# Self-attention scores of a head pair as separate matmuls on the two 64-row halves of TensorE's array

### Which function is being tuned?

```python
q = _apply_rope(proj(WQ_w, WQ_b), cos, sin)
k = _apply_rope(proj(WK_w, WK_b), cos, sin)
scores = jnp.einsum('bhqd,bhkd->bhqk', q, k) / jnp.sqrt(jnp.asarray(D_K, x.dtype))
causal = jnp.tril(jnp.ones((T, T), dtype=bool))
scores = jnp.where(causal[None, None, :, :], scores, -jnp.inf)
attn = jax.nn.softmax(scores, axis=-1)
out = jnp.einsum('bhqk,bhkd->bhqd', attn, v)
...
x = x + _L0_attn_ref(_layernorm(x, axis=-1), ...)
x = x + _L0_xattn_ref(_layernorm(x, axis=-1), ctx_1024, ctx_1024, fside_BxS2_0, ...)
x = x + _L0_ffn_ref(_layernorm(x, axis=-1), ...)
```

### What was edited?

Keys and queries of the pair's first head now lie at partitions 0 to 47 and those of the second at 64 to 111, each with three rows for the maximum behind them. Each head has its own matmul on its 64-row half of the array and its own bank; the zero blocks of the queries are gone. The mask is added by two matmuls per head, one for each 64 rows of the mask, each with a stationary operand `pick` of 64 rows. The score banks for the maxima are filled two at a time, after a wait for one more drained bank. A batch's operands come in four loads where there were three.

```diff
 def load_self_operands(sp, scr, stacks, b, s):
-    sp.dma_start(stacks.kb[s][0:2 * PROWS, :, :],
-                 scr["ks_self"][:, :, :, toks].rearrange("e r n t -> (e r) n t")).then_inc(stacks.loaded[s], 16)
     for par in range(2):
-        sp.dma_start(stacks.qb[s][PROWS * par:PROWS * (par + 1), par, :, :],
-                     scr["qs_self"][DK * par:DK * (par + 1), :, :, toks].rearrange("d r n t -> (d r) n t"))\
-          .then_inc(stacks.loaded[s], 16)
+        for dst, src in ((stacks.kb[s], scr["ks_self"]), (stacks.qb[s], scr["qs_self"])):
+            sp.dma_start(dst[HALF * par:HALF * par + PROWS, :, :],
+                         src[DK * par:DK * (par + 1), :, :, toks].rearrange("d r n t -> (d r) n t"))\
+              .then_inc(stacks.loaded[s], 16)
...
-                    dve.tensor_copy(mask[:, i, :, :], mask32[:, i, :].unsqueeze(1).broadcast_to([P, 4, P]))
+                    dve.tensor_copy(mask[:, i, :, :, :],
+                                    mask32[:, i, :, :].unsqueeze(2).broadcast_to([P, 2, 4, P]))
+                dve.tensor_copy(pick[:], pick32[:])
...
                 def scores_rows(use, r, s, a, wait):
-                    par, qt, gj, cnt = self_banks()[a]
                     if wait:
-                        pe.wait_ge(drained, use - 2)
-                    keys = (qt + 1) * P
-                    rows = slice(0, 2 * PROWS)
+                        pe.wait_ge(drained, use - 1)
+                    _, qt, gj, cnt = self_banks()[a]
+                    keys, banks = (qt + 1) * P, (ring[r], ring[(r + 1) % 3])
                     for n in range(cnt):
-                        pe.matmul(ring[r][:, n * keys:(n + 1) * keys],
-                                  qb[s][rows, par, gj + n, qt * P:(qt + 1) * P],
-                                  kb[s][rows, gj + n, 0:keys],
-                                  start=(n == 0), stop=False, skip_group_check=True)
-                    out = ring[r][:].rearrange("p (n k) -> p n k", n=cnt)[:, :, qt * P:keys]
-                    pe.matmul(out, identb[:], mask[:, 0, 0:cnt, :], start=False, stop=True,
-                              skip_group_check=True).then_inc(filled, 1)
+                        for par in range(2):
+                            pe.matmul(banks[par][:, n * keys:(n + 1) * keys],
+                                      qb[s][half(par, PROWS), gj + n, qt * P:(qt + 1) * P],
+                                      kb[s][half(par, PROWS), gj + n, 0:keys],
+                                      start=(n == 0), stop=False, skip_group_check=True)
+                    for h in range(2):
+                        for par in range(2):
+                            out = banks[par][:].rearrange("p (n k) -> p n k", n=cnt)
+                            mm = pe.matmul(out[:, :, qt * P + HALF * h:keys], pick[half(par), h, :],
+                                           mask[half(par), 0, h, 0:cnt, HALF * h:P],
+                                           start=False, stop=(h == 1), skip_group_check=True)
+                            if h == 1:
+                                mm.then_inc(filled, 1)
...
-                        rows = slice(0, 2 * (PROWS + MP))
                         for j in range(2):
-                            pe.matmul(S[:, u % 2, j, 0:2 * w],
-                                      kb[s][rows, 2 * g + j, kt * P:(kt + 1) * P],
-                                      qb[s][rows, :, 2 * g + j, kt * P:T],
-                                      start=True, stop=False, skip_group_check=True)
-                            mm = pe.matmul(
-                                S[:, u % 2, j, 0:2 * w].rearrange("p (c q) -> p c q", c=2)[:, :, 0:P],
-                                identb[:], mask[:, 1, 0:2, :], start=False, stop=True,
-                                skip_group_check=True)
+                            for par in range(2):
+                                rows = half(par, PROWS + MP)
+                                pe.matmul(S[:, u % 2, par, j * w:(j + 1) * w],
+                                          kb[s][rows, 2 * g + j, kt * P:(kt + 1) * P],
+                                          qb[s][rows, 2 * g + j, kt * P:T],
+                                          start=(j == 0), stop=False, skip_group_check=True)
+                        for h in range(2):
+                            for par in range(2):
+                                out = S[:, u % 2, par, 0:2 * w].rearrange("p (j q) -> p j q", j=2)
+                                mm = pe.matmul(out[:, :, 0:HALF * (h + 1)], pick[half(par), h, :],
+                                               mask[half(par), 1, h, 0:2, 0:HALF * (h + 1)],
+                                               start=False, stop=(h == 1), skip_group_check=True)
                         mm.then_inc(scored, 1)
```

More of the change, by code:

```diff
@@ L334, in norm_tensor, with self_projection_stage @@
     mm.then_inc(nm.turned, 1)
-def self_projection_stage(nc, io, scr, banks, x, xn, xnT, v_all, bo, U, stacks, operands, mask,
+def self_projection_stage(nc, io, scr, banks, x, xn, xnT, v_all, bo, U, stacks, operands, mask, pick,
                           ident, identb, context):
@@ L350, in self_projection_stage @@
         rest = [sb(f"rest{n}", [D, CK]) for n in "qk"]
-        mask32 = sb("mask32", [P, 2, P])
+        mask32, pick32 = sb("mask32", [P, 2, 2, P]), sb("pick32", [P, 2, P])
         nm = Norm(nc, ctx, "p_n_")
@@ L376, in _ @@
                 sp.dma_start(mask32[:], io["masks"]).then_inc(masks_in, 16)
+                sp.dma_start(pick32[:], io["pick"]).then_inc(masks_in, 16)
                 context.load_first(sp, io)
@@ L451, in _ @@
                 norm_vector(dve, nm, x, xn, 1)
-                dve.wait_ge(masks_in, 16)
+                dve.wait_ge(masks_in, 32)
                 for i in range(2):
-                    dve.tensor_copy(mask[:, i, :, :], mask32[:, i, :].unsqueeze(1).broadcast_to([P, 4, P]))
+                    dve.tensor_copy(mask[:, i, :, :, :],
+                                    mask32[:, i, :, :].unsqueeze(2).broadcast_to([P, 2, 4, P]))
+                dve.tensor_copy(pick[:], pick32[:])
                 dve.wait_ge(cst_in, 16)
@@ L583, in over_pairs, with self_attention_stage @@
     batch(B - 1, 1, B // 2 - 1, False, True)
-def self_attention_stage(nc, io, scr, ring, S4, U, x, v_all, bo, stacks, operands, mask, next_stacks,
-                         ident, identb, context, next_norm):
+def self_attention_stage(nc, io, scr, ring, S4, U, x, v_all, bo, stacks, operands, mask, pick,
+                         next_stacks, ident, identb, context, next_norm):
     with ExitStack() as ctx:
@@ L610, in self_attention_stage @@
         MC = 2 * GJ * MP
-        NL = 3
+        NL = 4
         def base(b, first):
@@ L632, in maxima_rows @@
                     for par in range(2):
-                        row = 2 * PROWS + MP * par
-                        sp.dma_start(qb[s][row:row + MP, par, :, :].rearrange("p j q -> p (j q)"),
+                        row = HALF * par + PROWS
+                        sp.dma_start(qb[s][row:row + MP, :, :].rearrange("p j q -> p (j q)"),
                                      mrows[MC * par:MC * (par + 1), :]).then_inc(m_in[s], 16)
@@ L667, in _, with half @@
             def _(pe):
+                def half(par, rows=HALF):
+                    return slice(HALF * par, HALF * par + rows)
                 def scores_rows(use, r, s, a, wait):
-                    par, qt, gj, cnt = self_banks()[a]
                     if wait:
-                        pe.wait_ge(drained, use - 2)
-                    keys = (qt + 1) * P
-                    rows = slice(0, 2 * PROWS)
+                        pe.wait_ge(drained, use - 1)
+                    _, qt, gj, cnt = self_banks()[a]
+                    keys, banks = (qt + 1) * P, (ring[r], ring[(r + 1) % 3])
                     for n in range(cnt):
-                        pe.matmul(ring[r][:, n * keys:(n + 1) * keys],
-                                  qb[s][rows, par, gj + n, qt * P:(qt + 1) * P],
-                                  kb[s][rows, gj + n, 0:keys],
-                                  start=(n == 0), stop=False, skip_group_check=True)
-                    out = ring[r][:].rearrange("p (n k) -> p n k", n=cnt)[:, :, qt * P:keys]
-                    pe.matmul(out, identb[:], mask[:, 0, 0:cnt, :], start=False, stop=True,
-                              skip_group_check=True).then_inc(filled, 1)
+                        for par in range(2):
[11 more added lines that the diff above has]
+                                mm.then_inc(filled, 1)
                 def turn_maxima(use, r, nsplit):
@@ L701, in values @@
                                            vv[s][:, kt, 4 * g + t, :],
-                                           probs[:, u % 4, j, par * w:(par + 1) * w],
+                                           probs[:, u % 4, par, j * w:(j + 1) * w],
```

(31 more changed lines are left out.)

### What does the profiler show before the change?

The page is one execution under the profiler, slowest core; times in us unless marked ns, Lnnn a source line. Parts: engine busy times, 40 slices in busy tenths (PEclk is TensorE's granted clock), DMA queues, the critical chain, the costliest instruction groups (busy, mean ns, idle before and its releaser), DMA issues. The chain is left out here.

```text
span 1039.9 us, 25944 instructions
## 1 busy us (share of the span) xinstructions
PE 934.9 (90%) x8720; PEld 463.0 (45%) x8720; DVE 829.6 (80%) x1930; ACT 595.3 (57%) x697; POOL 160.4 (15%) x231
## 2 busy tenths in 40 slices
PE   2749999999389999999999999999999997999998
PEld 1324555555123333333333333333333333888887
DVE  7945667665589999999999999999999953655554
ACT  2414444445316667777777777777777786422221
POOL 7555223333100000000000000000000002300000
PEclk9979999999659999999999999999999997899999
DMA  5361666667753223241423132413232200000000
GB/s 159 124 194 46 231 233 226 230 233 244 194 195 88 40 40 78 41 77 39 77 39 77 39 75 40 77 38 73 42 68 47 40 2 1 1 11 1 10 10 10
DMA packets 55049, 90.68 MB, mean 87 GB/s; under 512 B 8288, under 2 KB 39264, under 8 KB 54616
## 3 DMA queue, kind: packets, MB, share of 16 engines
q1 hardware_dynamic: 55000, 90.04, 33.1%
HBM read 50.46 MB, written 37.98 MB: 85 GB/s over the span
## 5 line engine op out<-in xcount | busy, mean ns | idle before, releaser
L1298 DVE TENSOR_REDUCE x_pmax<-ring 128x1 f32<-128x400 f32 (+1 forms) x1024 | 516.5, 567 | 18.7 <-PE ring L1143 10.8
L1260 ACT ACTIVATE x_probs<-S 128x1024 f32<-128x1024 f32 (+1 forms) x416 | 423.6, 1026 | 159.3 <-PE S L1187 153.7
L1143 PE MATMUL ring<-x_k,x_q 51*128 51x400 bf16 (+1 forms) x1024 | 240.1, 345 | 28.5 <-DMA x_v<-scr_v 11.0
L1163 PE MATMUL U<-x_probs,x_v 128*9 128x256 f32 (+1 forms) x3328 | 258.9, 383 | 0.5 <-ACT x_u L1251 0.3
L1187 PE MATMUL S<-x_q,x_k 54*128 54x256 bf16 (+1 forms) x1664 | 165.2, 277 | 1.0 <-ACT x_probs L1260 0.8
L1143 PEld LDWEIGHTS ring<-x_k,x_q 51*128 51x128 bf16 x1024 | 85.6, 94 | 127.5 <-DVE x_pmax L1298 89.3
L1187 PEld LDWEIGHTS S<-x_q,x_k 54*128 54x128 bf16 (+1 forms) x1664 | 49.3, 96 | 162.9 <-issue 93.0
L791 ACT ACTIVATE s_probs<-S 128x1024 f32<-128x1024 f32 x64 | 51.6, 811 | 80.1 <-PE S L731 78.9
L1508 ACT ACTIVATE e_silu<-S 128x512 f32<-128x512 f32 x64 | 38.3, 598 | 100.9 <-PE S L1443 100.9
L1274 POOL TENSOR_TENSOR x_mparts<-x_nmax,x_zero 128x8 bf16<-128x8 f32 x32 | 6.4, 200 | 533.4 <-DVE x_nmax L1302 533.4
L1163 PEld LDWEIGHTS U<-x_probs,x_v 128*9 128x9 f32 (+1 forms) x3328 | 49.7, 89 | 80.0 <-issue 77.6
(11 more groups left out here) (172 smaller groups left out, 880.5 us busy)
## 6 DMA issues: line engine op xcount, KB each, us to landing
scr_ks<-c_k SPq DMA_DIRECT2D x48, 400.2 KB, 6.6
x_k<-scr_ks SPq DMA_DIRECT2D x64, 300.2 KB
scr_v<-c_v SPq DMA_DIRECT2D x8, 936.0 KB, 7.8
x_v<-scr_v SPq DMA_DIRECT2D x32, 234.0 KB
c_ctx<-in_ctxT SPq DMA_DIRECT2D x8, 800.5 KB, 6.5
e_wd<-scr_ks_self SPq DMA_DIRECT2D x8, 384.0 KB, 4.3
x_q<-scr_qs SPq DMA_DIRECT2D x64, 48.0 KB
scr_qs_self<-x_k SPq DMA_DIRECT2D x10, 256.0 KB, 3.8
```

What stands on the lines that cost most here:

```text
L1143: pe.matmul(ring[r][:, 0:CW[c]], qb[g][rows, j, qt * P:(qt + 1) * P], kb[g][rows, j, CO[c]:CO[c] + CW[c]], start=True, stop=True)\
L1163: mm = pe.matmul(U[32 * t:32 * t + VW, 0:T], vv[g][0:m, kt, t, :], probs[0:m, (g * KT + kt) % 4, par, j * T:(j + 1) * T], start=(kt == 0), ...
L1260: act.activation(probs[0:m, u % 4, :, :], S[0:m, u % 2, :, :], ACT.Exp)\
L1298: dve.tensor_reduce(pmax[:, par, 2 * j + qt, c:c + 1], ring[r][:, 0:CW[c]], AX.X, ALU.max).then_inc(drained, 1)
```

### How long did it take before?

| what | value |
|---|---|
| time, median of 3 runs | 1042.48 us (1040.18 to 1046.12) |
| the profiled execution | 1041.73 us, span 1039.9 us |
| PE busy | 934.9 us, 90% of the span |
| VectorE (DVE) busy | 829.6 us, 80% |
| ScalarE (ACT) busy | 595.3 us, 57% |
| granted TensorE clock, mean | 0.957 of full speed |
| stretch 110 to 230 us, PE and DVE busy | 91 to 95% and 66 to 67% of each 40 us |
| last instruction's chain | 15% of the span in PE's own instructions of the expert stage |

### Faster or slower?

New time over old: 1.0527, so slower.

The changed kernel takes 1098.72 us (1093.49 to 1101.39) against 1043.85 us before: the ratio is 1.0527, 95% interval 1.0486 to 1.0568. The forecast was 1042 us, with 1049 us as its upper end. The profiled execution took 1100.69 us, with a mean granted TensorE clock of 0.908 where there was 0.957.

A forecast was written before the change was run, and what follows sets the result against it. Self-attention's loop is bound by TensorE only in part, VectorE pacing steps 2 to 4. Batches 0.5 us faster to 0.4 slower sum to about nothing over seven; the last batch's gain pays the start: 1042 us, 1034 to 1049.

The forecast's parts named there:

- The load's step: Self-attention's operand load per batch: three issues of about 0.68 us become four, so operands can land up to 0.7 us later.
- the wait ahead of step 2: Self-attention's loop, eight steps a batch: before step 2 TensorE waits 1.46 us for the next batch's operands.
- the halves overlap: Self-attention's half-array matmuls run together, as seemingly in cross-attention (98 ns each), halving columns streamed; an even step 0.67 to 0.39 us.
- the steps that count: Self-attention's loop: only savings of steps 0, 5, 6 and 7 count, 0.5 to 0.9 us a batch.
- VectorE decides in steps 2 to 4: Self-attention's loop: VectorE's maxima over score banks set the pace there, twelve taking 7.4 us of about 9.
- the pairs: Score banks filled two at a time, one bank of slack: about 0.1 us VectorE bubbles per pair, some 0.3 us a batch.
- The last batch: Self-attention's last batch, which has no maxima, gains 1 to 1.5 us.
- the start: Start pays about 1 to 1.5 us: mask copies (0.75 us for two) double, one more issue ahead of the first maxima.
- The bet for "faster": Loads land no later, halves overlap fully: 0.9 us a batch plus last batch's gain, 1035 us; faster by over 0.5%: 0.25.

### Why was the prediction wrong?

The main cause of the measured 5.3% (54.9 us) is two side effects of the change, and neither has to do with how many columns are streamed: a new place of cross-attention's loop in TensorE's program, worth 34.1 us (1098.7 us, and 1064.6 us with the loop moved back), and operands that land later and bring TensorE's clock down, which make up nearly all of the rest, about 22 us (1064.6 against 1042.3 us). I forecast 1042 us and no change.

1. **Missed entirely: where the loop of cross-attention lies in TensorE's program.** The forecast added up self-attention alone and put every later stage at nothing. The change makes the code ahead of that loop longer, by 344 instructions as I counted them in the built program (no trace shows this count). The loop itself is the same, and yet cross-attention went from 581.6 to 615.3 us: at each of five jumps back TensorE stood still for 4.3 to 5.0 us, 23.0 us in all, then ran at its 1.2 GHz level for some microseconds, and 76 packets of instructions were moved instead of 30. With 168 instructions that do nothing put ahead of the loop, the changed kernel's cross-attention took 581.2 us and 32 packets; with 88 put into the kernel before, that one's took 615.1 us and 75 packets, and the kernel 1078.3 instead of 1041.5 us. The Trainium skill, "Runtime: NRT & Kernel Launch", section "Instruction fetch mechanics", states an instruction memory of 2048 instructions for TensorE, refilled in blocks of 256, and that a taken branch to a block outside a window of two waits until it is fetched. The trace agrees in the packets of 16 KB and in a wait at the jump, up to 5 us; it doesn't agree on a window of two, as one turn of this loop has at least 1500 instructions (752 matmuls and as many weight loads a batch) and the kernel before makes the same jumps with no such wait over 0.5 us.

2. **The load's step had its size wrong and its consequence missing.** I said that four issues instead of three land the operands up to 0.7 us later and that this is paid as waiting, some 0.7 us a batch at most. The fourth issue itself costs nothing visible: the kernel before with four loads took 1041.6 against 1040.4 us. But in the changed kernel the operands were used 7.0 us after the first issue instead of 6.0, the wait ahead of step 2 grew from 1.3 to 2.1 us in the mean of six batches, and after it TensorE's granted clock fell to its lower level. With the second head's loads written to partitions 51 to 98 in place of 64 to 111 (a kernel for timing alone, as its matmuls then read shifted rows) about 0.3 us of the landing came back; the kernel's time, 1060.2 against 1064.6 us, lies within the noise. The remainder is unexplained.

3. **The consequence: the clock.** From 110 to 230 us the granted clock was 0.80 instead of 1.00, a batch took 28.8 instead of 23.8 us, and VectorE waited 0.42 to 1.60 us for a pair of banks that it should have found ready. With the operands requested one wait earlier the clock was 1.00 again over this stretch and a batch took 23.1 us; with the code's place repaired, that one edit took the kernel from 1064.6 to 1032.0 us. So the late operands are shown to be the trigger. Why they cost the clock here and not in the kernel before is argued, not shown. The kernel before, with four loads, had one wait of 2.42 us and stayed at 1.00. The half-array matmuls ran at 1.00 once the operands came early, except in the first batch, where the clock fell for some 4 us with no matmul waiting for an operand and three waits of 0.8 us for VectorE ahead of it. And the fall isn't certain: in one profile of the change with its loop moved back it came in five of six batches, and not behind a wait of 1.92 us. Filling bank by bank didn't help (clock 0.76, 1079.8 us with 11 us of exposed padding). This fits a long wait together with the halves, which leave TensorE less work around it (busy 3.87 of 5 us behind the wait, where the full array was busy 4.78); which of the matmuls matters was not tried. The Trainium skill, "TensorE: Matmul & The Clock Gate", section "HAM oscillation — how this bites in real kernels", describes a kernel whose clock falls at each wait for a DMA; the trace of the change agrees, with six waits of 1.9 to 2.2 us and a clock of 0.50 behind each, and the two waits named above, of 2.42 and 1.92 us, had no such fall behind them.

4. **Right that the halves overlap, and the gain just below my range.** I took this from cross-attention, where a score matmul on half of the array is busy 98 ns. That number didn't show it, as busy time holds the way through the array; the starts do, four score matmuls of 256 columns in 0.23 us. The timeline of 440 to 446 us of the kernel before:

```profile
441.36 0.39 PE L1187 MATMUL S<-x_q,x_k 54*128 54x256 bf16 x4
441.59 0.35 PE L1143 MATMUL ring<-x_k,x_q 51*128 51x401 bf16 x2
```

With the change an even step's masked scores take 0.40 us where the next matmuls follow at once (0.39 forecast, 0.67 before). In the steps that count the gain is smaller: the even ones, 0 and 6, go from 0.76 to 0.49 and from 0.67 to 0.49 us, and the odd ones, 5 and 7, stay at 0.63, as the matmul behind them waits for ScalarE. That is about 0.45 us a batch, just below my 0.5 to 0.9. The even step 4 of the change with the early request, from 128 to 133 us:

```profile
129.20 0.39 PE L742 MATMUL S<-e_wg,e_wd 51*128 51x256 bf16 x4
...
129.60 0.39 PE L685 MATMUL ring<-e_wd,e_wu 48*128 48x128 bf16 x8
```

5. **Right that VectorE decides in steps 2 to 4, and the pairs cost more than I said.** I gave 0.3 us a batch for them. With the early request in both, so that no operand is late, the old matmuls take 22.5 us a batch and the halves 23.1: all told the change costs 0.6 us a batch in the loop even at the full clock, and with 0.45 us gained in the other steps this leaves about 1 us a batch to the pairs (an estimate). VectorE waits 0.2 to 0.3 us for a pair. The last batch, for which I counted a gain of 1 to 1.5 us, takes 20.6 instead of 21.2 us.

6. **Wrong side at the start.** I charged the start with 1 us or more for the larger masks. They do take 0.5 us longer, but self-attention's first exponential comes at 74.7 instead of 77.5 us, for a reason argued below. This head start and the 0.6 us a batch nearly cancel, so both kernels come out alike (1032.0 and 1033.5 us) once their operands are early.

The bet for "faster" in the forecast was 1035 us, from an overlap without a late load. That kernel exists, at 1032 us, but the kernel before with the same early request takes 1033.5 us: the gain is the request's.

### What carries over to other kernels?

Before believing that an edit changes only the stage it stands in, compare the instruction packets of the two pages and look for waits marked "issue" at each turn of later loops: code ahead of a loop can shift it to a place where its instructions are fetched again at each turn, which cost 34 us here. An edit that takes work off an engine should be checked for the waits next to that work: the engine becomes idler there, and a wait that was harmless may take its clock down. And price a wait that exists already before working on what surrounds it: moving one wait of the load queue was worth 8.5 us, more than halving the columns.

### What did the runs show of the hardware?

- Code position alone, shifted by 88 instructions that do nothing, made cross-attention 33.5 us longer, 3.2% of the kernel.
- A wait already satisfied is not free on TensorE: 336 of them, built as 168 instructions, made the stretch ahead of cross-attention 11.6 us longer, and 176, built as 88, made it 2.8 us longer. The 80 instructions between cost 8.8 us, 0.11 us each; about 7 us of either padding lay in time in which TensorE had nothing to do (an estimate from these two).
- GpSimd's fills seem to slow VectorE. The change makes a queries tile half as large, so GpSimd's fills of them end earlier, and VectorE's sixteen normalisations, unchanged, take 9.36 instead of 12.23 us. The timelines of 2 to 26 us, before and after:

```profile
9.68 3.51 POOL L233 MEMSET e_wu<- 128x4096 bf16 x1
...
10.98 12.23 DVE L313 TENSOR_SCALAR xn<-x,p_n_meanvar,p_n_rstd 128x128 f32<-128x128 f32 x16
...
13.13 3.54 POOL L200 MEMSET c_v<- 128x1872 f32 x2
```

```profile
7.96 1.80 POOL L233 MEMSET e_wu<- 128x2048 bf16 x1
...
9.70 3.33 POOL L200 MEMSET c_v<- 128x1872 f32 x2
...
10.98 9.36 DVE L312 TENSOR_SCALAR xn<-x,p_n_meanvar,p_n_rstd 128x128 f32<-128x128 f32 x16
```

The last fill ends at 16.7 us before and at 13.0 us after. That the fills are the reason is argued from these rows; it was not tried by itself.
- While the four loads of the change ran (127.4 to 128.9 us) the DMA engines' busy share was over 1.2 but they moved 153 to 165 GB/s. At the same distance from the first issue, 4.5 to 6.0 us, the kernel before moved 280 to 327 GB/s at a share of 1.21 and 1.03, and with four loads 298 to 325 at 1.21 and 1.23: as busy, and slower. What makes them slower wasn't found.
